# Two experts' V projections cut into halves and laid between the blocks of their K

## The chip, the cores and the metric

The kernel runs on all 8 cores of one Trainium2 chip, each core on 2 of the 16 images, with no exchange between cores. The metric is the time of one execution in microseconds (us) on the slowest core. A "pass" below is one matmul instruction as the hardware runs it: each fp32 matmul of the source appears in the trace as two passes, each with a weight load of its own.

## What is computed

A small vision transformer of two layers on 16 images with 36 tokens each and a model width D of 256. A token embedding, a linear-attention layer, a routed mixture of feed-forward experts and an attention over heads come first; the change does not touch them. The last stage is a mixture of four complete encoder layers ("experts"), and all four are computed for every token:

```python
def _encoder_layer(x, iw, ib, ow, ob, l1w, l1b, l2w, l2b, n1w, n1b, n2w, n2b):
    qkv = x @ iw.T + ib
    q, k, v = jnp.split(qkv, 3, axis=-1)      # 16 heads of 16
    attn = jax.nn.softmax(jnp.einsum('bhqd,bhkd->bhqk', q, k) / scale, axis=-1)
    o = jnp.einsum('bhqk,bhkd->bhqd', attn, v) ...
    x = _layernorm(x + o @ ow.T + ob, n1w, n1b)
    ff = jax.nn.relu(x @ l1w.T + l1b) @ l2w.T + l2b
    return _layernorm(x + ff, n2w, n2b)
gate_logits = x.mean(axis=1) @ gate_w.T + gate_b          # top 2 of 4, per image
h = h + jnp.einsum('be,ebsd->bsd', gate_weights * mask, expert_outs)
```

## The kernel before, in words

The program of every engine is an order written out by hand; engines meet at semaphores alone. What TensorE runs in the last stage is the list from line 1035 to line 1110, and an instruction that must wait holds up all that stand behind it on its engine.

The 72 tokens of a core stand transposed in `xt` (two blocks of 128 features by 72 tokens). For expert e, `project_k` (line 859) and `project_q` (873) make K and Q transposed, 128 features at a time: the weight block of 128x128 is stationary, `xt` with 72 columns streams, and two blocks of features are summed, so a call has 2 matmuls or 4 passes, and K as a whole 8 passes (recorded at line 867; Q at 881). V is made the other way round (`project_v`, line 898): a block of `xt` is stationary (128x72), 256 columns of the weight stream, 2 matmuls or 4 passes (recorded at line 563 in `project`). Expert e = 1 is the second one and e = 3 the fourth.

V must then stand three times one below the other over the partitions. For expert 0, `project_first_v` (887) gets that from TensorE itself: the stationary operand is `xt3`, the tokens of an image repeated three times (108 columns), one call for each of the 2 images, 4 passes each (recorded at line 891), into `a_bank[2]`. For experts 1 to 3 ScalarE copies V out of PSUM (`copy_v`, 1238, recorded at 1243), SyncE's queue sends six small DMAs that replicate it (`replicate_v`, 438, recorded at 445), and VectorE masks the copies into `v_stack` (`values`, 1500, recorded at 1511). SyncE also has the last two weight loads, `e3_up` and `e3_down`, behind `replicate_v(1)` in its queue.

The places in PSUM matter. V of expert 1 goes to `a_bank[0]`, V of expert 3 to `a_bank[2]` (`v_place`, 389). `transpose_probs` (926, recorded at 937) writes `a_bank[0]` too, so for expert 0 it waits not only for the exponentials but also for ScalarE to have copied V of expert 1:

```python
pe.wait_ge(exp_ready, e + 1)
if e == 0:
    pe.wait_ge(ev_copied, 1)
```

After the transposes come Q of expert 1, probabilities times V (`probs_values`, 942, recorded at 952), the scores of expert 1 (recorded at 920), the transposed output (959), and expert 0's output projection (`project_out`, 963, recorded at 968). From there a chain over VectorE and GpSimd, `attn_norm` (1544 to 1556) with the root at line 484, normalises the tokens; `transpose_z1` (recorded at 570) and `affine1` on ScalarE (1235) lead to the feed-forward part. Its up and down products are laid between each other (`up_down`, 979): a matmul of `up` (weight block of 128x128 stationary, 72 columns stream, line 992), then a matmul of `down` (`hid`, 128x72 stationary, 128 columns stream, line 1017), and so on.

The loop at 1066 goes over the experts. In its turn for e = 0 it also holds V, K and Q of expert 3, `gates_transposed` (1022, a transpose of 72x4, recorded at 1026) and `gated_bias` (1028, a matmul with 4 rows, recorded at 1032). The gates go over ScalarE (line 1277) between these two; the result of the second, on VectorE, becomes the start of the sum of all experts (1624). The latter comes ahead of `values(2)` on VectorE, and `probs_values(2)` waits for both. ScalarE's order is the list from 1249 to 1286, VectorE's from 1583 to 1631.

Of the kernel before, what the change touches and what calls it, by code (L numbers as in the profile page):

```python
# [12 lines left out]
P = 128  # L13
CORES = 8
IMAGES = 16
IMG = IMAGES // CORES
TOK = 36
T = IMG * TOK
D = 256
C = D // P  # L20
# [148 lines left out]
def build_tower(nc, patches, weights, biases, rows, residuals, router, gate, be2, constants, out):  # L169
# [4 lines left out]
    with ExitStack() as ctx:  # L174
# [34 lines left out]
        xt = sb("xt", [P, C, T])  # L209
# [144 lines left out]
        ek_full, eq_full, ev_full, ev_ready = (sem(n) for n in ("ek_full", "eq_full", "ev_full", "ev_ready"))  # L354
# [5 lines left out]
        o_full, o_ready, o_t_full, o_t_ready = (sem(n) for n in ("o_full", "o_ready", "o_t_full", "o_t_ready"))  # L360
# [8 lines left out]
        def weight(name, k, n, cols):  # L369

            at = place[name].start + k * n
            return w[:, at + cols.start:at + cols.stop]
# [16 lines left out]
        def v_place(e):  # L389
            return [a_bank[0], f_bank[0], a_bank[2]][e - 1][0:T, 0:D]  # L390
# [163 lines left out]
        def _(pe):  # L554
# [45 lines left out]
            for part in range(W1_PARTS):  # L600
                wait_weight(f"tok_w1{part}")
                for c in range(C):
                    for k in range(KW * part, KW * (part + 1)):
                        last = nc.tensor.matmul(tok_bank[c][:, 0:T], w[:, D * k + P * c:D * k + P * (c + 1)], xp[:, k],  # L604
                                                start=k == 0, stop=k == KP - 1)
# [184 lines left out]
            for k in range(C):  # L790
                for r, f in quarters:
                    nc.tensor.matmul(q_rest_bank[r], x_rest[:, k, r], weight("l1_qkv", k, 3 * D, f),
                                     start=False, stop=k == C - 1)
# [62 lines left out]
            norm_transposed()  # L856
            t.more(norm_t_ready, C)

            def project_k(e, c):

                wait_weight(f"e{e}_qkv")
                if e == 2:
                    pe.wait_ge(k_ready, C * e)
                if e == 3:
                    pe.wait_ge(scores_in, e)
                for k in range(C):
                    last = nc.tensor.matmul(k_place(e)[:, T * c:T * (c + 1)],
                                            weight(f"e{e}_qkv", k, 3 * D, slice(D + P * c, D + P * (c + 1))), xt[:, k],
                                            start=k == 0, stop=k == C - 1)
                if c == C - 1:  # L870
                    last.then_inc(ek_full, 1)

            def project_q(e, c):

                wait_weight(f"e{e}_qkv")
                if e == 2:
                    pe.wait_ge(q_ready, C * e)
                if e == 3:
                    pe.wait_ge(scores_in, e)
                for k in range(C):  # L880
                    last = nc.tensor.matmul(q_place(e)[:, T * c:T * (c + 1)],
                                            weight(f"e{e}_qkv", k, 3 * D, slice(P * c, P * (c + 1))), xt[:, k],
                                            start=k == 0, stop=k == C - 1)
                if c == C - 1:
                    last.then_inc(eq_full, 1)

            def project_first_v(i):

                pe.wait_ge(stacked, 1)
                for k in range(C):  # L890
                    last = nc.tensor.matmul(a_bank[2][0:STACK * TOK, D * i:D * (i + 1)],
                                            xt3[:, IMG * k + i].rearrange("p s t -> p (s t)"),
                                            weight("e0_qkv", k, 3 * D, slice(2 * D, 3 * D)),
                                            start=k == 0, stop=k == C - 1)
                if i == IMG - 1:
                    last.then_inc(first_v_full, 1)

            def project_v(e):

                if e == 2:  # L900
                    pe.wait_ge(gate_in, 1)
                if e == 3:
                    pe.wait_ge(o_ready, IMG * 2)
                wait_weight(f"e{e}_qkv")
                project(v_place(e), xt, f"e{e}_qkv", 3 * D, slice(2 * D, 3 * D)).then_inc(ev_full, 1)

# [115 lines left out]
            def gates_transposed():  # L1022

                pe.wait_ge(ev_copied, 3)
                pe.wait_ge(gate_ready, 1)
                nc.tensor.transpose(a_bank[2][0:EXPERTS, 0:T], gw[:], ident(tokens, T)).then_inc(gate_t_full, 1)

            def gated_bias():

                pe.wait_ge(gates_dma, 16 * 3)  # L1030
                pe.wait_ge(gate_t_ready, 1)
                nc.tensor.matmul(a_bank[2][0:T, 0:D], gw_t[:], be2_rows[:], start=True, stop=True).then_inc(base_full, 1)
# [3 lines left out]
                project_k(0, c)  # L1036
            for c in range(C):
                project_q(0, c)
            project_v(1)
            scores(0)  # L1040
            add_bias(f_bank[0][0:T, 0:EXPERTS], "gate_b")
            pe.wait_ge(means_ready, 1)
# [1 line left out]
                last = nc.tensor.matmul(f_bank[0][0:T, 0:EXPERTS], xm_t[:, c].rearrange("p i t -> p (i t)"), gt[:, c],  # L1044
                                        start=False, stop=c == C - 1)
            last.then_inc(logits_full, 1)
            project_first_v(0)
            project_first_v(1)
            project_k(1, 0)
            project_k(1, 1)  # L1050
            transpose_probs(0)
            project_q(1, 0)
            project_q(1, 1)
# [12 lines left out]
            for e in range(EXPERTS):  # L1066
                n = e + 1
                if n < EXPERTS:
                    probs_values(n)
                elif e:  # L1070
                    for c in range(C):
                        down(e - 1, FB - 3, c)
                if e:
                    up_down(e, 0, e - 1, FB - 2)
                    up_down(e, 1, e - 1, FB - 1)
                else:
                    up(e, 0)
                    up(e, 1)
                if n + 1 < EXPERTS:
                    scores(n + 1)  # L1080
                up(e, 2)
                if n < EXPERTS:
                    transpose_out(n)
                up_down(e, 3, e, 0)
                if e == 0:
                    project_v(3)
                up_down(e, 4, e, 1)
                if n < EXPERTS:
                    project_out(n)
                up_down(e, 5, e, 2)  # L1090
                if e == 0:
                    gates_transposed()
                    project_k(3, 0)
                    project_k(3, 1)
                up_down(e, 6, e, 3)
                if e == 0:
                    gated_bias()
                    project_q(3, 0)
                    project_q(3, 1)
                if n + 1 < EXPERTS:  # L1100
                    transpose_probs(n + 1)
                up_down(e, 7, e, 4)
                if n + 1 != EXPERTS:
                    for c in range(C):
                        down(e, 5, c)
                if n < EXPERTS:
                    transpose_z1(n)
# [5 lines left out]
        def _(act_e):  # L1113
# [90 lines left out]
            def queries(e):  # L1204
                act_e.wait_ge(eq_full, e + 1)
                if e == 0:
                    act_e.wait_ge(pads_zero, 2)
                for c in range(C):
                    a.activation(qt[:, e, c, 0:T], features(q_place(e), c), ACT.Identity, bias=bc(f"e{e}_bq", c)
                                 ).then_inc(q_ready, 1)  # L1210

            def exponentials(e):
                act_e.wait_ge(scores_in, e + 1)
                a.activation(ex[:], ex[:], ACT.Exp, scale=HD ** -0.5).then_inc(exp_ready, 1)  # L1214
# [23 lines left out]
            def copy_v(e):  # L1238
                act_e.wait_ge(ev_full, e)
                if e > 2:  # L1240

                    act_e.wait_ge(ev_dma, 16 * IMG * STACK * (e - 2))
                a.activation(v_tok[e % 2], v_place(e), ACT.Copy).then_inc(ev_copied, 1)

            def relu(e, j):
                act_e.wait_ge(eup_full, FB * e + j + 1)
                a.activation(hid[:, j], up_place(j), ACT.Relu, bias=bc(f"e{e}_b1", j)).then_inc(relu_ready, 1)  # L1247

            queries(0)
            copy_v(1)  # L1250
            exponentials(0)
            probs_t(0)
            queries(1)
            outputs_t(0)
# [7 lines left out]
            for e in range(EXPERTS):  # L1262
                n = e + 1
                relu(e, 0)
                relu(e, 1)
                relu(e, 2)
                if n < EXPERTS:
                    outputs_t(n)
                relu(e, 3)
                if n + 1 < EXPERTS:  # L1270
                    exponentials(n + 1)
                if e == 0:
                    copy_v(3)
                relu(e, 4)
                if e == 0:
                    act_e.wait_ge(gate_t_full, 1)
                    a.activation(gw_t[:], a_bank[2][0:EXPERTS, 0:T], ACT.Copy).then_inc(gate_t_ready, 1)
                relu(e, 5)
                relu(e, 6)
                if e == 0:  # L1280
                    queries(3)
                if n + 1 < EXPERTS:
                    probs_t(n + 1)
                relu(e, 7)
                if n < EXPERTS:
                    affine1(n)
# [415 lines left out]
```

## Time and profile before

| | |
|---|---|
| median of 3 runs | 136.72 us (136.69 to 136.82) |
| profiled execution | 136.43 us |
| its span on core 4, the slowest | 134.1 us (cores: 133.4 to 134.1) |
| TensorE busy with matmuls | 123.9 us, 92% of the span |
| VectorE, ScalarE, GpSimd busy | 71.5, 44.2, 30.5 us |

Times in the rows further down count from the start of the span of core 4. The chain of waits goes back from the last instruction, at each step to what released it or to the instruction ahead of it on its engine; its pieces run from the end of the piece before to their own end. In the timeline a start is that of the first instruction of a group; the ends of matmuls are modelled, and the next matmul can start before the end shown.

### The profile page before, as it was taken

The page shows a single profiled execution, that of the slowest core. Times are in us where ns is not written, and L with a number is a line of the kernel's source. Part 1 is how long each engine was busy: PE and PEld are TensorE (multiplying, and loading weights), DVE is VectorE, ACT ScalarE, POOL GpSimd, SP SyncE. Part 2 cuts the span into 40 slices and gives each one's busy share as a digit, 9 for nine tenths or more (in the row PEclk, how much of TensorE's full clock was granted, in tenths as well). Part 3 has the DMA queues.
Part 4 walks back from the last instruction along what each step waited for, and adds up shares of the span by engine and source line. Part 5 has one row for each costly group of instructions (what it writes and reads, how often), then busy time and mean ns, then how long its engine had stood idle before and what let it go on. Part 6 is the DMA issues. An engine that isn't in the chain of part 4 may idle for free.

```text
span 134.0 us, 3170 instructions; the slowest of 8 cores (133.4 to 134.1 us)
## 1 busy us (share of the span) xinstructions
PE 123.9 (92%) x1229; PEld 109.8 (82%) x1229; DVE 71.5 (53%) x195; ACT 44.2 (33%) x122; POOL 30.5 (23%) x47
## 2 busy tenths in 40 slices
PE   6999688999999999799999899979999999999970
PEld 6997466899889998579889779748889899998960
DVE  0003472600573557558682857879758686651522
ACT  3001821365361114211000125264446356525310
POOL 8301300100100000141910810033144017226201
PEclk9999999999999999999999999999999999999997
DMA  3999999999999999999999741297000100000000
GB/s 67 231 252 280 333 302 311 325 324 323 317 329 329 306 268 218 242 270 407 326 276 314 290 179 37 84 301 306 27 0 18 53 2 5 0 0 5 0 0 22
DMA packets 7583, 25.72 MB, mean 192 GB/s; under 512 B 1365, under 2 KB 2601, under 8 KB 6289
## 3 DMA queue, kind: packets, MB, share of 16 engines
q1 hardware_dynamic: 7280, 25.25, 60.9%
q10 hardware_dynamic: 290, 0.28, 0.7%
q8 instruction: 10, 0.16, 0.5%
q14 instruction: 3, 0.02, 0.1%
HBM read 24.79 MB, written 0.07 MB: 186 GB/s over the span
## 4 chain that ended last, share of the span: by engine, by line
PE 76%; DVE 10%; issue 6%; POOL 3%; ACT 2%; POOLq 0%; DVEq 0%; ACTq 0%
PE f_bank L576 10%; PE f_bank L992 7%; PE f_bank L1017 7%; PE a_bank L563 4%; PE f_bank L722 4%; PE f_bank L563 4%; POOL rstd L484 3%; PE a_bank L745 3%; PE a_bank L686 3%; PE a_bank L968 3%; DVE h L1411 2%; PE s_bank L745 2%; PE a_bank L604 2%; PE s_bank L920 2%; PE f_bank L675 2%
## 5 line engine op out<-in xcount | busy, mean ns | idle before, releaser
L484 POOL TENSOR_TENSOR rstd<-var_eps,minus_half 72x1 f32<-72x1 f32 x14 | 8.4, 603 | 87.6 <-DVE var_eps L1304 79.1
L992 PE MATMUL f_bank<-x,w 128*128 128x72 f32 x128 | 21.5, 260 | 0.2 <-ACT x L1235 0.2
L992 PEld LDWEIGHTS f_bank<-x,w 128*128 128x128 f32 x128 | 19.0, 191 | 1.4 <-issue 0.8
L576 PE MATMUL f_bank<-zeros 128*128 128x128 f32 x118 | 17.9, 308 | 1.1 <-DVE zeros L1339 1.1
L576 PEld LDWEIGHTS f_bank<-zeros 128*128 128x128 f32 x118 | 16.5, 218 | 2.0 <-DVE zeros L1339 1.1
L1017 PE MATMUL f_bank<-w,hid 128*72 128x128 f32 x96 | 17.6, 274 | 0.0
L1247 ACT ACTIVATE hid<-f_bank,bias 128x72 f32<-128x72 f32 x32 | 10.2, 319 | 14.7 <-PE f_bank L992 14.5
L722 PE MATMUL f_bank<-xt,w 128*128 128x72 f32 x72 | 11.4, 258 | 0.0
L722 PEld LDWEIGHTS f_bank<-xt,w 128*128 128x128 f32 x72 | 10.2, 191 | 0.0
L1302 DVE BATCH_NORM_STATS2 stats<-a_bank 72x6 f32<-72x256 f32 x4 | 1.7, 428 | 15.9 <-PE a_bank L686 7.4
L1017 PEld LDWEIGHTS f_bank<-w,hid 128*72 128x72 f32 x96 | 10.1, 145 | 0.0
L745 PE MATMUL a_bank<-w,scratch 128*72 128x128 f32 x40 | 7.2, 274 | 0.3 <-ACT scratch L1177 0.3
L1130 ACT ACTIVATE z<-centred,rstd 72x128 f32<-72x128 f32 x5 | 2.0, 401 | 13.2 <-POOL rstd L484 13.2
L1342 DVE BATCH_NORM_STATS2 stats<-a_bank 72x6 f32<-72x256 f32 x1 | 0.4, 428 | 11.0 <-PE a_bank L616 11.0
L563 PE MATMUL a_bank<-w,xt 128*72 128x256 f32 x20 | 5.2, 382 | 0.5 <-ACT xt L1163 0.5
L1177 ACT ACTIVATE scratch<-f_bank 128x144 f32<-128x144 f32 x9 | 2.5, 290 | 9.2 <-PE f_bank L722 9.2
L1411 DVE SCALAR_TENSOR_TENSOR h<-a_bank,gates,h 72x256 f32<-72x256 f32 x8 | 3.8, 480 | 2.8 <-PE a_bank L745 2.2
L745 PE MATMUL s_bank<-w,scratch 128*72 128x128 f32 x28 | 5.2, 274 | 0.0
L686 PE MATMUL a_bank<-w,hid 128*72 128x128 f32 x32 | 5.2, 273 | 0.0
L1017 PE MATMUL a_bank<-w,hid 128*72 128x128 f32 x32 | 5.1, 273 | 0.0
L745 PEld LDWEIGHTS a_bank<-w,scratch 128*72 128x72 f32 x40 | 4.3, 144 | 0.4 <-issue 0.4
L1214 ACT ACTIVATE scratch<-scratch 100x576 f32<-100x576 f32 x4 | 2.7, 683 | 5.0 <-DVE scratch L1528 5.0
(241 smaller groups left out, 251.8 us busy)
## 6 DMA issues: line engine op xcount, KB each, us to landing
w<-in_weights SPq DMA_DIRECT2D x10, 1024.0 KB, 20.9
w<-in_weights SPq DMA_DIRECT2D x6, 768.0 KB, 22.2
w<-in_weights SPq DMA_DIRECT2D x8, 512.0 KB, 18.2
w<-in_weights SPq DMA_DIRECT2D x12, 256.0 KB, 16.5
w<-in_residuals SPq DMA_DIRECT2D x5, 288.0 KB
w<-w SPq DMA_DIRECT2D x18, 36.0 KB
scratch<-in_patches ACTq DMA_DIRECT2D x1, 216.0 KB, 5.2
kc<-in_constants SPq DMA_DIRECT2D x1, 211.0 KB, 10.0
```

Source lines behind the costliest of these rows:

```text
L484: nc.gpsimd.tensor_tensor(rstd[:, n:n + 1], var_eps[:, n:n + 1], minus_half[:], ALU.pow).then_inc(rstd_ready, 1)
L563: last = nc.tensor.matmul(o, lhs[:, k], weight(name, k, n, cols), start=start and k == 0, stop=stop and k == kn - 1)
L576: nc.tensor.matmul(o[:, 0:P], zeros[:], zeros[:], start=True, stop=True)
L686: product = nc.tensor.matmul(total[:, f], hid[:, j], weight("l0_down", j, D, f), start=False, stop=j == FB - 1 and c == C - 1)
L722: last = nc.tensor.matmul(f_bank[e // 2 % 3][:, T * (e % 2):T * (e % 2 + 1)], weight(f"moe_up{g}", k, n * P, slice(P * j, P * (j + 1))), x ...
L745: product = nc.tensor.matmul((total if r < 0 else routed_place(r))[:, f], act_t[:, e], weight(f"moe_down{g}", j, D, f), start=r >= 0 and c ...
L968: product = nc.tensor.matmul(o, ot[:, k], weight(f"e{e}_out", k, D, slice(0, D)), start=k == 0, stop=k == C - 1)
L992: product = nc.tensor.matmul(up_place(j), weight(f"e{e}_up", k, FF, slice(P * j, P * (j + 1))), x1[:, k], start=k == 0, stop=k == C - 1)
L1017: product = nc.tensor.matmul(o[:, f], hid[:, j], weight(f"e{e}_down", j, D, f), start=j == 0 and c == 0 and not last, stop=j == FB - 1 and ...
L1214: a.activation(ex[:], ex[:], ACT.Exp, scale=HD ** -0.5).then_inc(exp_ready, 1)
L1247: a.activation(hid[:, j], up_place(j), ACT.Relu, bias=bc(f"e{e}_b1", j)).then_inc(relu_ready, 1)
L1411: v.scalar_tensor_tensor(h[:], routed_place(r), gates[:, r:r + 1], h[:], ALU.mult, ALU.add).then_inc(residual_ready if r == ROUTED - 1 els ...
```

## The change

V of experts 1 and 3 is no longer one product of 256 columns. Each matmul is split into two of 128 columns, and each of these four is placed behind one matmul of the same expert's K. Expert 1: V leaves its place ahead of expert 0's scores, and the first of the two `project_first_v` calls takes that place; ScalarE's copy of V moves behind the exponentials of expert 0. Expert 3: V leaves its place behind `up_down(0, 3)` and goes between K's matmuls two places later; `gates_transposed` moves behind `up_down(0, 6)`, and `gated_bias` behind Q of expert 3; ScalarE's copy of V and of the gates move to match. The wait of `transpose_probs(0)` stays as it is.

```diff
-            def project_k(e, c):
+            def project_k(e, c, v_of=None):
...
                     last = nc.tensor.matmul(k_place(e)[:, T * c:T * (c + 1)],
                                             weight(f"e{e}_qkv", k, 3 * D, slice(D + P * c, D + P * (c + 1))), xt[:, k],
                                             start=k == 0, stop=k == C - 1)
-                if c == C - 1:
-                    last.then_inc(ek_full, 1)
+                    if c == C - 1 and k == C - 1:
+                        last.then_inc(ek_full, 1)
+                    if v_of is not None:
+                        project_v_half(v_of, c, k)
...
+            def project_v_half(e, k, f):
+
+                if e == 3 and k == 0 and f == 0:
+                    pe.wait_ge(o_ready, IMG * 2)
+                half = slice(P * f, P * (f + 1))
+                last = nc.tensor.matmul(v_place(e)[:, half], xt[:, k],
+                                        weight(f"e{e}_qkv", k, 3 * D, slice(2 * D + P * f, 2 * D + P * (f + 1))),
+                                        start=k == 0 and f == 0, stop=k == C - 1 and f == C - 1)
+                if k == C - 1 and f == C - 1:
+                    last.then_inc(ev_full, 1)
...
-            project_v(1)
+            project_first_v(0)
             scores(0)
             add_bias(f_bank[0][0:T, 0:EXPERTS], "gate_b")
...
-            project_first_v(0)
             project_first_v(1)
-            project_k(1, 0)
-            project_k(1, 1)
+            project_k(1, 0, 1)
+            project_k(1, 1, 1)
             transpose_probs(0)
...
                 up_down(e, 3, e, 0)
-                if e == 0:
-                    project_v(3)
                 up_down(e, 4, e, 1)
                 if n < EXPERTS:
                     project_out(n)
                 up_down(e, 5, e, 2)
                 if e == 0:
-                    gates_transposed()
-                    project_k(3, 0)
-                    project_k(3, 1)
+                    project_k(3, 0, 3)
+                    project_k(3, 1, 3)
                 up_down(e, 6, e, 3)
                 if e == 0:
-                    gated_bias()
+                    gates_transposed()
                     project_q(3, 0)
                     project_q(3, 1)
+                    gated_bias()
...
             queries(0)
+            exponentials(0)
             copy_v(1)
-            exponentials(0)
             probs_t(0)
...
+                relu(e, 4)
+                relu(e, 5)
                 if e == 0:
                     copy_v(3)
-                relu(e, 4)
+                relu(e, 6)
                 if e == 0:
                     act_e.wait_ge(gate_t_full, 1)
                     a.activation(gw_t[:], a_bank[2][0:EXPERTS, 0:T], ACT.Copy).then_inc(gate_t_ready, 1)
-                relu(e, 5)
-                relu(e, 6)
-                if e == 0:
                     queries(3)
```

## Rows read from the trace of the kernel before

**Rows 1.** The page: busy time by engine, granted clock in 40 slices.

```profile
PE 123.9 (92%) x1229; PEld 109.8 (82%) x1229; DVE 71.5 (53%) x195; ACT 44.2 (33%) x122; POOL 30.5 (23%) x47
...
PEclk9999999999999999999999999999999999999997
```

**Rows 2.** Chain of waits, 77 to 82 us: start, us, what.

```profile
77.40 0.87 PE a_bank L563 x4
...
79.40 1.82 PE a_bank L891 x8
81.21 0.84 PE f_bank L867 x8
```

**Rows 3.** Chain of waits, 86 to 91 us.

```profile
86.64 0.88 PE a_bank L968 x4
...
90.43 0.32 PE a_bank L570 x2
```

**Rows 4.** Timeline, 77 to 88 us: start, us, engine, line, operation, idle before.

```profile
77.23 1.03 PE L563 MATMUL a_bank<-w,xt 128*72 128x256 f32 x4
...
78.30 0.38 ACT L1243 ACTIVATE w<-a_bank 72x256 f32<-72x256 f32 x1 [0.28 <-PE a_bank L563]
78.71 4.68 SPq L445 DMA_DIRECT2D w<-w  x6
...
80.59 0.68 ACT L1214 ACTIVATE scratch<-scratch 100x576 f32<-100x576 f32 x1 [1.91 <-DVE scratch L1528]
...
81.89 0.68 PE L937 MATMUL a_bank<-kc,scratch 100*108 100x100 f32 x6
...
87.54 0.42 DVE L1548 TENSOR_TENSOR w<-a_bank,w 72x256 f32<-72x256 f32 x1 [0.45 <-PE a_bank L968]
```

**Rows 5.** Chain of waits, 121 to 122.5 us.

```profile
121.44 0.42 ACT x L1235
121.86 0.14 issue
121.99 0.41 PE f_bank L992 x2
```

**Rows 6.** Chain of waits, 94 to 101.5 us.

```profile
94.68 0.86 PE a_bank L563 x4
...
97.59 0.18 PE f_bank L992 x2
97.77 0.22 PE f_bank L1017 x2
97.99 0.07 PE a_bank L1026
98.05 0.93 PE s_bank L867 x8
...
99.82 0.58 PE a_bank L1032 x2
100.40 1.04 PE s_bank L881 x8
```

**Rows 7.** Timeline, 88 to 104 us.

```profile
88.74 0.69 DVE L1511 TENSOR_TENSOR scratch<-w,kc 108x512 f32<-108x512 f32 x1
...
96.00 0.76 DVE L1528 TENSOR_TENSOR scratch<-s_bank,mx 100x576 f32<-100x576 f32 x1
...
100.78 0.95 DVE L1511 TENSOR_TENSOR scratch<-w,kc 108x512 f32<-108x512 f32 x1
...
103.27 0.67 PE L952 MATMUL a_bank<-scratch 108*36 108x48 f32 x24
```

**Rows 8.** DMA issues, 75 to 134 us: form, count, KB each, median us to landing.

```profile
w<-in_weights SPq DMA_DIRECT2D x2, 1024.0 KB, 8.4
```

**Rows 9.** Timeline of SyncE's DMA issues, 105 to 111 us: the third replication's last ones.

```profile
104.29 2.23 SPq L445 DMA_DIRECT2D w<-w  x3
```

**Rows 10.** Busy time by stretch behind it: engines, granted clock, DMA share, GB/s.

```profile
107.50:110.00 2.50, 2.50 (x23) 2.25 (x22) 2.17 (x5) 1.50 (x5) 0.20 (x1) 1.00 0.00 0
```

More of the change, by code:

```diff
@@ L901, in project_v @@
                     pe.wait_ge(gate_in, 1)
-                if e == 3:
-                    pe.wait_ge(o_ready, IMG * 2)
                 wait_weight(f"e{e}_qkv")
```

## The prediction

> **What bounds the kernel now.** I read the page first: TensorE is busy 92% of the span, at a granted clock of 0.9 or more in every slice until the last [rows 1], so the full 2.4 GHz holds throughout and what counts is the order and width of TensorE's instructions. Then I read the chain of waits through the last stage. Around both places of the change it runs over TensorE alone, instruction behind instruction [rows 2, 6]. Between them it leaves TensorE once: from expert 0's output projection over VectorE to the transposes of the normalised tokens [rows 3, 4]. VectorE sat idle for 0.45 us until that projection was done [rows 4], so whatever delays TensorE ahead of it delays the whole chain by as much. A microsecond lost or saved ahead of 86 us, or in the stretch from 94 to 101 us, therefore reaches the end, unless some other wait takes it up. Last I read the timeline of ScalarE, VectorE and the DMA queue at those places for such waits [rows 4, 7].
>
> **Part 1: halves between the blocks of K, by themselves.** The trace of before holds this very pattern. A matmul of `up` has a stationary 128x128 and 72 streamed columns, as K has; a matmul of `down` has a stationary 128x72 and 128 streamed columns, as half a V has. Laid alternately, the pair takes 0.18 + 0.22 = 0.40 us [rows 6]. An expert's K and V become four such pairs: 4 x 0.40 = 1.60 us. Apart, V took 0.87 us and K 0.84 us for expert 1 [rows 2], 0.86 and 0.93 us for expert 3 [rows 6]. So the gain is 1.71 - 1.60 = 0.11 us and 1.79 - 1.60 = 0.19 us. Bounds: if the pairs ran as the separate kinds do, K as 0.84 and four halves as 4 x 0.22 = 0.88, there would be losses of 0.01 and 0.02 us; gains of up to 0.15 and 0.23 if a pair took a hundredth less. I take the pair, since its shapes are the same.
>
> One rule speaks against this part. The Trainium skill, "TensorE: Matmul & The Clock Gate", section "The mechanism" in its part on packing, says that a weight load overlaps a running matmul only where the row groups differ, and its section "LDWEIGHTS" gives columns divided by 1.2 in ns, so 60 ns for 72 columns. Halving adds four such loads to each V, all in the same row group; by the rule the two experts would cost an estimated 8 x 0.06 = 0.48 us more. The trace speaks against it: the two passes of a `down` take 0.22 us with their loads, just half of what two of V's four passes take at twice the columns (0.87 / 2 = 0.44) [rows 2, 6], so no load shows.
>
> **Part 2: first V ahead of the scores.** One call of `project_first_v` takes 1.82 / 2 = 0.91 us, and it takes the slot of V's 0.87 us [rows 2]: 0.04 us longer there, nothing gained, for the two calls cost the same in both orders. Its stationary operand, the repeated tokens, is made by VectorE right behind `xt`, ahead of K of expert 0's masks, which the scores wait for anyway.
>
> **Part 3: the wait that the change adds.** `transpose_probs(0)` writes the bank where V of expert 1 lies, and waits until ScalarE has copied it. Before, that copy ran at 78.30 us, 3.6 us ahead of the transposes at 81.89 [rows 4]: free. Now V's last matmul is the instruction right ahead of the transposes. Step by step: `project_first_v(1)` ends at 79.40 + 0.04 + 0.91 = 80.35; the four pairs end at 81.95. ScalarE started its copy 0.04 us after V's modelled end (77.23 + 1.03 = 78.26, then 78.30) and took 0.38 us [rows 4]: it ends at 82.37. It is free by then, the exponentials being done at 80.59 + 0.68 = 81.27 [rows 4]. From ScalarE's end to TensorE's next start the trace shows 0.14 us [rows 5]: the transposes start at 82.51 in place of 81.89, **0.62 us later**, with part 1's 0.11 us already spent. Bounds for this wait: the copy alone without the passing on, 0.44 us; a tenth more at either hand-over, 0.8 us.
>
> Behind the waiting instruction stand Q of expert 1, probabilities times V, the scores of expert 1 and the output projection of expert 0, all on TensorE in one line; ScalarE's and VectorE's steps between them start from TensorE's results and move along. The chain of waits passes from one TensorE group to the next up to the projection's end at 87.52 [rows 3], with no piece on another engine in between. I carry the 0.62 us in full to the end.
>
> Past SyncE's queue: `replicate_v(1)` starts when the copy ends, at 82.4 in place of 78.71. Its six issues take 4.68 us [rows 4] and end at 87.1. The issues of the third replication ended at 104.29 + 2.23 = 106.52, and from 107.50 on no DMA engine was busy [rows 9, 10]: 1.0 us. So the copies are there at about 88.1, and VectorE wants them at 88.74 + 0.62 = 89.36 [rows 7]. It is covered with 1.2 us to spare; past that it would cost directly, since the normalised tokens stand behind it on VectorE. `e3_up` and `e3_down` are issued 3.7 us later and land 8.4 us after [rows 8], near 96; their first use is at 121.99 [rows 5]. Replication 2 queues behind them and lands near 97, wanted at 100.78 [rows 7]: covered.
>
> **Part 4: expert 3 in the loop.** V leaves its 0.86 us slot, so the next groups come that much earlier: the pairs of K and V would start at 97.99 - 0.86 = 97.13. K of expert 3 needs VectorE to have read the scores, done at 96.00 + 0.76 = 96.76 [rows 7]: covered by 0.4 us. The pairs end at 98.73, the copy of V at 98.73 + 0.04 + 0.38 = 99.15, and one `up_down` of 0.80 us runs over it before `gates_transposed` at 99.53: covered, by 0.24 us after the passing on. On ScalarE the copy now stands ahead of a relu whose input that `up_down` makes only around 99.3, so it holds up nothing; GpSimd's order does not change. `gated_bias`, behind Q, ends around 99.53 + 0.07 + 0.93 + 0.58 = 101.1 where it ended at 100.40 [rows 6]; the sum's start and `values(2)` on VectorE are 0.7 us later, so the 0.95 us of `values(2)` end near 102.4, while probabilities times V want them at 103.27 - 0.2 = 103.1 [rows 7]: covered by 0.7 us. The narrow gates matmuls lengthen what follows (Q, behind one, takes 1.04 us where K takes 0.93 [rows 6]); moved, they do it to other neighbours. Between saving that 0.11 and paying it once more I take zero. So this part gains 0.19 us, bounds 0.05 to 0.35.
>
> **The sum.** + 0.62 - 0.19 = + 0.43 us. Against the profiled execution, 136.43 + 0.43 = 136.86 us; the median of the runs shown stands 0.29 us above that execution, so the forecast for the median is 136.72 + 0.43 = **137.15 us**, 0.3% slower. About 0.2% (0.27 us) is what a measurement of this kernel can tell from no change.
>
> **Rivals.**
> *The wait is taken up (faster).* If the 0.62 us fell into idle time of TensorE, only the gains of parts 1 and 4 would be left: 0.11 + 0.19 = 0.30 us, 136.42 us. The place is there: TensorE is idle while VectorE normalises, ahead of the transposes at 90.43. It decides as soon as over half of the wait is absorbed before the output projection. Against it: that idle time lies behind the projection, not ahead, and VectorE waited 0.45 us for it [rows 4]. Chance 0.09.
> *Wait and gains nearly cancel.* The wait at its low end of 0.44 us and expert 3 at its high end of 0.35 us leave + 0.1 us, 136.8 us. For it: two hand-overs are known to 0.1 us only. Chance 0.20.
> *The loads show.* By the skill's rule above the pairs would cost more. As a mechanism here: four more loads each hold up a half. From rows, the bound is a K that stays at 0.84 and 0.93 and halves that take 0.88: no gain for either expert, and a sum of 0.62 + 0.12 + 0.02 = + 0.76 us, 137.5 us. By the page's 0.48 us it would be 136.72 + 0.43 + 0.48, an estimated 137.6 us. Against it stands the measured pair. Chance 0.04.
> *Copies of V late.* If replication takes 1.2 us longer than the third one did, each further tenth lies in front of the normalised tokens: at 0.3 us beyond it, 137.45 us. Against it: the queue holds nothing else at that time. Chance 0.03.
>
> **How the numbers follow.** The forecast has the rest, 0.64. Slower by over 0.2% is the forecast with the last two rivals, 0.71; within 0.2% is the second, 0.20; faster the first, 0.09. The range starts at 136.7, which leaves out most of the first rival, and ends at 137.5, the row bound of the third.
>
> **What would show it.** In the profile after: the group of line 937 at 81.9 us starts near 82.5, with idle time of TensorE ahead of it put down to ScalarE's line 1243; that copy at about 82.0; pairs of K and V at 0.40 us; the output projection of expert 0 and the normalisation 0.6 us later than before; the transposes of expert 2 only 0.4 us later. Wrong would be a group of line 937 that starts before 82.1, or a normalisation that starts at the old time after a late projection.

## The result

| | before | after |
|---|---|---|
| median of 12 runs each | 136.74 us | 137.25 us |
| ratio of the runs | | 1.0038 (95%: 1.0026 to 1.0049) |
| profiled execution | 136.43 us | 136.97 us |

The change makes the kernel 0.4% slower, 0.52 us by the ratio; the forecast was 137.15 us against 136.72, 0.43 us. The ratios, here and below, leave out disturbed executions, here one of the 12 of each kernel. TensorE has 8 passes more and is busy 0.1 us longer; its granted clock is 0.9 or more in every slice up to the last, as in [rows 1]. The page of after, busy time by engine and the granted clock in 40 slices:

```profile
PE 124.0 (92%) x1237; PEld 110.3 (82%) x1237; DVE 71.1 (53%) x195; ACT 44.4 (33%) x122; POOL 30.1 (22%) x47
...
PEclk9999999999999999999999999999999999999996
```

The chain of waits of after (start, us, what) answers to [rows 2] and [rows 4]. Line 867 is K, 905 half a V, 893 the replicated first V, 1251 ScalarE's copy of V, 948 the transposes of the probabilities:

```profile
79.60 0.95 PE a_bank L893 x4
80.55 0.17 PE f_bank L867 x2
80.72 0.22 PE a_bank L905 x2
...
81.74 0.18 PE f_bank L867 x2
81.92 0.23 PE a_bank L905 x2
82.15 0.02 issue
82.17 0.39 ACT w L1251
82.56 0.14 issue
82.70 0.70 PE a_bank L948 x6
```

The pairs take 0.40 us, as in [rows 6]. Then the chain leaves TensorE, which it did not do here before: 0.02 us to ScalarE, 0.39 for the copy, 0.14 back. The wait that the forecast added is there, piece by piece.

The timeline of after at the same place (start, us, engine, line, operation, idle before and who ended it), with the two queues that could have turned the wait into something worse:

```profile
82.58 4.64 SPq L445 DMA_DIRECT2D w<-w  x6
...
82.70 0.70 PE L948 MATMUL a_bank<-kc,scratch 100*108 100x100 f32 x6 [0.56 <-ACT w L1251]
...
88.36 0.42 DVE L1555 TENSOR_TENSOR w<-a_bank,w 72x256 f32<-72x256 f32 x1 [0.45 <-PE a_bank L979]
...
89.57 0.69 DVE L1518 TENSOR_TENSOR scratch<-w,kc 108x512 f32<-108x512 f32 x1
```

The replication of V starts right behind the copy, and the masking of its result on VectorE (line 1518) starts without idle time, as it did in [rows 7]: covered. VectorE still waits 0.45 us for the output projection, the same as in [rows 4]: so the projection is late, and the normalisation with it.

The chain of waits of after through the loop answers to [rows 3] and [rows 6]:

```profile
87.46 0.88 PE a_bank L979 x4
...
91.26 0.32 PE a_bank L570 x2
...
97.95 0.19 PE s_bank L867 x2
98.15 0.22 PE a_bank L905 x2
...
99.56 0.18 PE f_bank L1003 x2
...
100.36 0.07 PE a_bank L1037
100.42 0.89 PE s_bank L883 x8
101.31 0.58 PE a_bank L1043 x2
101.89 0.66 PE a_bank L948 x6
```

V and K of the fourth expert take 99.56 - 97.95 = 1.61 us, where they took 0.86 + 0.93. Q behind the gates' transpose takes 0.89 where it took 1.04 behind `gated_bias`. Two more lines of the chain of before stand against these:

```profile
98.98 0.22 PE f_bank L992 x2
...
101.44 0.52 PE a_bank L937 x6
```

The `up` matmul behind K (line 992, now 1003) took 0.22 us and takes 0.18 behind half a V. The transposes took 0.52 us and take 0.66 now that they stand behind `gated_bias`.

Absolute starts don't compare well, since the cores begin the last stage up to 1.7 us apart from each other in one run. From the first matmul of K of expert 0 on, though, all cores of a run agree within 0.02 us (0.08 us at the end of the last column). So this table, worked out from the traces as the start of each group minus the start of that matmul (median of the cores), is used for everything below; the normalised tokens start where VectorE begins to write them:

```
                            before  after  only_fourth only_second free_bank whole_v q_first third_warm
transposes, expert 0          6.50   7.13     6.50        7.13        6.41     7.26    7.26     6.41
probs x V, expert 0           7.98   8.63     7.98        8.63        7.89     8.75    8.45     7.89
output projection, expert 0  11.08  11.73    11.08       11.73       10.99    11.85   11.40    11.38
normalised tokens, expert 0  14.48  15.14    14.48       15.13       14.39    15.26   14.81    14.79
transposes, expert 2         25.88  26.25    25.60       26.54       25.51    26.37   25.92    25.90
probs x V, expert 2          27.88  28.29    27.64       28.53       27.55    28.41   27.96    27.94
last addition on VectorE     56.13  56.54    55.89       56.79       55.80    56.67   56.22    56.19
```

Before to after: + 0.63 us at the transposes of expert 0, + 0.65 at the output projection, + 0.66 at the normalised tokens, + 0.41 from expert 2's probabilities times V to the end. That is the forecast of + 0.62, then - 0.19, as + 0.65 and - 0.24.

### The profile page after: what moved, and what is told of

Read it like the earlier page. It is cut to its first block, busy times and chain, and to the rows that moved or that the text cites. A ratio compares the mean times of both kernels' runs of the same rounds, so it can differ in the third digit from the quotient of the medians.

```text
span 134.6 us, 3185 instructions; the slowest of 8 cores (133.5 to 134.7 us)
## 1 busy us (share of the span) xinstructions
PE 124.0 (92%) x1237; PEld 110.3 (82%) x1237; DVE 71.1 (53%) x195; ACT 44.4 (33%) x122; POOL 30.1 (22%) x47
## 4 chain that ended last, share of the span: by engine, by line
PE 76%; DVE 10%; issue 6%; POOL 3%; ACT 2%; POOLq 0%; DVEq 0%; ACTq 0%
PE f_bank L576 10%; PE f_bank L1003 7%; PE f_bank L1028 7%; PE f_bank L722 4%; PE f_bank L563 4%; POOL rstd L484 3%; PE a_bank L745 3%; PE a_bank L686 3%; PE a_bank L979 3%; PE a_bank L563 3%; DVE h L1418 2%; PE a_bank L604 2%; PE s_bank L745 2%; PE s_bank L931 2%; PE f_bank L675 2%
## 5 line engine op out<-in xcount | busy, mean ns | idle before, releaser
L1418 DVE SCALAR_TENSOR_TENSOR h<-s_bank,gates,h 72x256 f32<-72x256 f32 x7 | 3.4, 480 | 1.9 <-PE s_bank L745 1.5
```

Of the source, the lines that this page charges most:

```text
L1418: v.scalar_tensor_tensor(h[:], routed_place(r), gates[:, r:r + 1], h[:], ALU.mult, ALU.add).then_inc(residual_ready if r == ROUTED - 1 els ...
```

## The experiments

Theory: the wait costs 0.62 us and reaches the end, the pairs give back 0.11 and 0.19. Rivals: the weight loads of the halves cost; the wait is absorbed; the late copies of V cost.

**The fourth expert alone.** Everything of the second expert as before:

```diff
-            project_first_v(0)
+            project_v(1)
             scores(0)
...
+            project_first_v(0)
             project_first_v(1)
-            project_k(1, 0, 1)
-            project_k(1, 1, 1)
+            project_k(1, 0)
+            project_k(1, 1)
...
+            copy_v(1)
             exponentials(0)
-            copy_v(1)
```

> Only the fourth expert's half of the change; the second expert's V, first V and ScalarE's copy stand as before. Theory (the wait ahead of the transposes costs 0.62 us, the halves of the fourth expert give back 0.19): 0.2 us faster than before, 0.7 us faster than the changed kernel; K and V in four pairs of 0.40 us, the transposes of line 948 for expert 2 starting 0.2 to 0.3 us earlier, counted from K of expert 0. Rival (the weight loads of the halves are what costs): pairs of over 0.44 us and a time 0.2 us or more above before.

Ratio to before 0.9991 (0.9981 to 1.0002), 136.61 us: a gain that the times alone can't tell from none, but the table can: the last addition is 0.24 us earlier, on every core. The transposes of expert 2 start 0.28 us earlier, as expected.

**The second expert alone.** V of the fourth whole again, the gates' two products and ScalarE's copies back in their places:

```diff
                 up_down(e, 3, e, 0)
+                if e == 0:
+                    project_v(3)
...
-                    project_k(3, 0, 3)
-                    project_k(3, 1, 3)
+                    gates_transposed()
+                    project_k(3, 0)
+                    project_k(3, 1)
                 up_down(e, 6, e, 3)
                 if e == 0:
-                    gates_transposed()
+                    gated_bias()
                     project_q(3, 0)
                     project_q(3, 1)
-                    gated_bias()
...
```

> Only the second expert's half of the change; V of the fourth, the gates and their copies stand as before. Theory: the whole loss and more, 0.6 us slower than before, 0.2 us slower than the changed kernel, with the transposes of expert 0 0.6 us later counted from K of expert 0 and everything behind them later by the same. Rival (the wait is taken up and the loss comes from the loop): as fast as before, within 0.2 us.

Ratio 1.0049 (1.0034 to 1.0063), 137.42 us; + 0.66 us at the end of the table. The two parts add up: + 0.66 - 0.24 = + 0.42, and the whole change shows + 0.41. So the loss comes from the second expert alone, and nothing between the two parts gives or takes.

**A free bank.** This version takes away what the transposes wait for. V of the second expert goes to the unused half of the bank of the gate logits; VectorE's read of the logits then waits for the copy:

```diff
-            return [a_bank[0], f_bank[0], a_bank[2]][e - 1][0:T, 0:D]
+            return [f_bank[0][0:T, D:2 * D], f_bank[0][0:T, 0:D], a_bank[2][0:T, 0:D]][e - 1]
...
-                if e == 0:
-                    pe.wait_ge(ev_copied, 1)
-                else:
+                if e:
                     pe.wait_ge(attn_taken, e)
...
             dve.wait_ge(logits_full, 1)
+            dve.wait_ge(ev_copied, 1)
```

> The changed kernel with V of the second expert in columns 256 to 511 of the bank of the gate logits, so that the transposes of expert 0 need not wait for ScalarE's copy; the copy itself, its place and the late replication stay. Theory: the wait of 0.6 us goes and both gains stay: 0.7 us faster than the changed kernel, 0.3 us faster than before; transposes of expert 0 start 0.1 us earlier than before, counted from K of expert 0. Rival (the late copies and the weight loads behind them cost, not the transposes): as slow as the changed kernel, within 0.2 us.

Ratio 0.9983 (0.9973 to 0.9992), 136.53 us: 0.17% faster than before, and 0.74 us less than after at the end of the table (55.80 against 56.54). The chain of waits of this kernel, around the transposes (line 945):

```profile
82.21 0.22 PE f_bank L905 x2
82.43 0.52 PE a_bank L945 x6
82.95 0.87 PE f_bank L883 x8
```

Half a V, transposes, Q, one behind the other on TensorE; the transposes start 0.09 us earlier than before. The copy starts at the same 6.61 us behind the first K as in after, and the replication and the loads behind it are just as late: they cost nothing. The rival that blamed them falls. This is the version that beats both.

**V whole, in the same place.**

```diff
-            project_k(1, 0, 1)
-            project_k(1, 1, 1)
+            project_k(1, 0)
+            project_k(1, 1)
+            project_v(1)
             transpose_probs(0)
```

> The changed kernel with V of the second expert undivided, right behind its K and right ahead of the transposes. Theory: the wait stays and the pairs' gain of 0.11 us goes: 0.1 to 0.2 us slower than the changed kernel, 0.6 us slower than before. Rival (halving costs through its extra weight loads): 0.1 us or more faster than the changed kernel.

Ratio 1.0041 (1.0026 to 1.0055), 137.28 us; against after + 0.12 to 0.13 us in the table, from the transposes on to the end. The chain of waits of this kernel:

```profile
80.65 0.84 PE f_bank L867 x8
81.49 0.88 PE a_bank L563 x4
...
82.39 0.39 ACT w L1252
...
82.92 0.70 PE a_bank L948 x6
```

K and V apart take 0.84 + 0.88 = 1.72 us, in pairs 81.92 + 0.23 - 80.55 = 1.60. Halving gains 0.12 us, its four additional weight loads included, and the same wait stands behind both. What costs is the place, not the halves.

**Something else in the wait.** Q of the second expert ahead of the transposes:

```diff
-            transpose_probs(0)
             project_q(1, 0)
             project_q(1, 1)
+            transpose_probs(0)
```

> The changed kernel with Q of the second expert ahead of the transposes of expert 0 in place of behind them, so that its 0.87 us fill the wait for ScalarE's copy. Theory: the transposes no longer wait, but ScalarE's two copies of their result, 1.3 us from the start of the transposes, now stand bare ahead of probabilities times V: these start 0.1 us later than in the changed kernel, which is 0.5 us slower than before. Rival (one filler is as good as another): the wait is gone, 0.4 us or more faster than the changed kernel.

Here the theory missed. Ratio 1.0009 (0.9998 to 1.0021), 136.94 us; 0.32 us faster than after at the end of the table, so the rival was nearer, though the wait did move as the theory had it. The timeline of this kernel (line 948 is the transposes, 1226 the first of ScalarE's two copies of them, 963 probabilities times V, 883 Q, 1217 ScalarE's copies of Q):

```profile
82.28 1.01 PE L883 MATMUL f_bank<-xt,w 128*128 128x72 f32 x8
...
83.12 0.68 PE L948 MATMUL a_bank<-kc,scratch 100*108 100x100 f32 x6
83.67 0.50 ACT L1226 ACTIVATE scratch<-a_bank 108x400 f32<-108x400 f32 x1 [0.81 <-PE a_bank L948]
...
84.29 0.52 ACT L1217 ACTIVATE qt<-f_bank,bias 128x72 f32<-128x72 f32 x2
84.32 0.67 PE L963 MATMUL a_bank<-scratch 108*36 108x48 f32 x24 [0.51 <-ACT scratch L1226]
...
84.95 0.64 PE L883 MATMUL f_bank<-xt,w 128*128 128x72 f32 x4
```

The expectation let probabilities times V wait for both of ScalarE's copies, 1.3 us. They wait for the first at their start and for the second four groups later, so they start 84.32 - 83.12 = 1.20 us behind the transposes, and TensorE idles 0.51 us there, no more than it did ahead of the transposes in after. That is 0.1 us of the miss, which is 0.28 in all (expected 0.1 later than in after, measured 0.18 earlier). The other 0.17 lies in the transposes: the expectation's figures put them at 8.63 + 0.1 - 1.3 = 7.43 us, and they start at 7.26, ahead of Q's modelled end (82.28 + 1.01 = 83.29 in the timeline, where they start at 83.12).

The start of probabilities times V (8.45 for 8.63) is 0.18 us of the gain. The rest is a second hand-over. Q of the third expert (84.95) may overwrite the bank only when ScalarE has taken Q of the second, 84.29 + 0.52 = 84.81, and starts 0.14 us behind that, as it does in every trace here. That copy comes earlier in this version, for Q was made earlier. In after, and in before, the same hand-over sat hidden in an idle time of 0.11 us that the profile puts down to nothing.

**The third expert as well.** On the version with the free bank:

```diff
+                if e == 2 and k == 0 and f == 0:
+                    pe.wait_ge(gate_in, 1)
...
-            project_k(2, 0)
+            project_k(2, 0, 2)
             project_out(0)
-            project_k(2, 1)
+            project_k(2, 1, 2)
             transpose_probs(1)
-            project_v(2)
             transpose_z1(0)
```

> The version with the free bank, and V of the third expert in halves between the blocks of its K as well, in place of its own slot behind the transposes of expert 1. Theory (a gain counts only where TensorE sets the end): half of that V now stands ahead of the output projection of expert 0 and delays it by 0.35 us, while the slot that it leaves lies in TensorE's idle time before the normalised tokens: 0.35 us slower than the version with the free bank, level with the kernel before. Rival (pairs pay wherever they lie): 0.1 us faster than the version with the free bank.

Ratio 1.0286 (1.0267 to 1.0305), 140.74 us: much slower than either side had it. On the one core whose clock stayed up, core 3, the last addition is at 56.20 us behind the first K, 0.40 us later than with the free bank, as the theory has it (0.35). On the other seven it is at 59.3 to 60.9. The clock row of the page of its slowest core; TensorE's timeline there; and its busy time by stretch (the last three numbers are granted clock, DMA share and GB/s):

```profile
PEclk9999999999999999999999999965599999999999
```

```profile
88.37 0.68 PE L947 MATMUL a_bank<-kc,scratch 100*108 100x100 f32 x6
90.67 0.32 PE L570 MATMUL a_bank<-kc,z 72*128 72x72 f32 x2 [1.62 <-DVE z L1561]
```

```profile
88.70:90.60 1.90, 0.35 (x5) 0.14 (x2) 1.43 (x5) 0.99 (x3) 0.95 (x1) 1.00 0.66 198
...
91.50:100.00 8.50, 8.50 (x63) 7.74 (x59) 4.99 (x16) 2.95 (x9) 1.25 (x2) 0.50 0.62 193
...
102.00:104.00 2.00, 2.00 (x23) 2.00 (x22) 0.90 (x4) 0.51 (x2) 0.84 (x2) 1.00 0.00 0
```

With V gone from its slot TensorE stands idle for 1.62 us ahead of the normalised tokens, where it was 0.81 us in before; right behind it the granted clock is 0.50, the 1.2 GHz level, and only past 100 us it is 1.00 again. From the transposes of the normalised tokens to those of expert 2 this core takes 15.3 us, core 3 takes 10.6. Yet core 3 had the same 1.62 us of idle time. Over the six executions the mean granted clock of 33 of the 48 cores was 0.98 or less; with the free bank it was 0.992 or more on every core of all twelve. So the fall came with the pause, but not with every pause; what spared the other cores stays open.

**Zeros in the empty slot.** Was it the idle time? Four products of zeros, 8 passes, go where V stood:

```diff
             transpose_probs(1)
+            stay_warm(a_bank[2], "third")
             transpose_z1(0)
```

> The version with the third expert's V in halves too, with four products of zeros (8 passes, 0.9 us) put into the slot that this V left, behind the transposes of expert 1. Theory (the 1.6 us in which TensorE stands idle there is what lets the granted clock fall): the clock stays at its upper level on all cores, and what is left is the 0.4 us by which the output projection is late against the version with the free bank: 0.1 us slower than the kernel before, within 0.2 us. Rival (the halves or the load of the chip, not the idle time, take the clock down): the clock falls to half again behind 90 us, and the time stays 3% above before.

Ratio 1.0000 (0.9981 to 1.0019), 136.84 us. The clock row of its page, and its timeline:

```profile
PEclk9999999999999999999999999999999999999997
```

```profile
89.34 1.08 PE L576 MATMUL a_bank<-zeros 128*128 128x128 f32 x8
91.12 0.32 PE L570 MATMUL a_bank<-kc,z 72*128 72x72 f32 x2 [0.71 <-DVE z L1562]
```

The idle time is down to 0.71 us, no core falls to the lower level in this stretch, and the end stands at 56.19 in the table, 0.39 us behind the free bank. Nothing reads the products. With them in the pause, the halves still in place, the fall is gone. One thing was not held fixed: these executions are from another chip than those with the pause, and that the chips differ in this is not ruled out; the kernel before took 136.86 us on this one, 136.77 on the other.

## Why the prediction was right

**The sum.** Forecast + 0.43 us, measured + 0.41 in the traces and 0.38% (0.26 to 0.49) in the times. The ratio's 0.52 us is a little more than the traces of the last stage hold; what lies ahead of the first K differs by core and run by more than that. That the sum came out within 0.02 us of the traces is in part luck: each part by itself measured + 0.66 and - 0.24 for a forecast of + 0.62 and - 0.19, and the two misses went against each other.

**The wait.** Forecast + 0.62 at the transposes, measured + 0.63; its parts were read off the same copy in its old place and another hand-over from ScalarE to TensorE (0.04 + 0.38 + 0.14 forecast, 0.02 + 0.39 + 0.14 measured). That it is carried in full was argued from VectorE's 0.45 us of waiting; shown by the second expert alone, + 0.66 at the end, and by the free bank, which takes it back. One premise was not quite so: between the transposes and the output projection TensorE does depend on another engine, for Q of the third expert waits for ScalarE's copy of Q of the second. It cost the forecast nothing, since that copy starts from TensorE's own result and moved along.

**The pairs.** Taken from a pattern of `up` and `down` with the same shapes, 0.40 us each: measured 0.40. Gains of 0.11 and 0.19 forecast; 0.12 measured for the second expert against V whole. The weight loads of after, by the view of line 905 (ns: least, median, most):

```profile
L905 PEld LDWEIGHTS a_bank<-w,xt x16: 145/145/145, 80.5 to 99.2; 128*72 128x72 f32 x16
```

Such a load takes 0.145 us and not the 0.06 us of the estimate, yet two passes of K and two of half a V, with a load each, take 0.40 us together, and against V whole the four additional loads do not show. By the Trainium skill's rule that a weight load overlaps running matmuls only where the row groups differ ("TensorE: Matmul & The Clock Gate", section "The mechanism") the halves should have cost; the traces speak against it in this form. The same section also lets a load run ahead into a background weight buffer, which would agree; no run here shows where the loads go.

**The fourth expert.** The term with the larger miss, 0.19 us for 0.24. Behind K's narrow passes the first `up` matmul took 0.22 us, behind half a V it takes 0.18, which saves 0.04 that the forecast left out. The order of the gates' products came out as the zero that was taken for it: Q saves 0.15, the transposes pay 0.14. All the covers named there held: copy, gates and `values(2)` delay nothing in the table. One was thinner than forecast, by the timeline of after:

```profile
96.83 0.76 DVE L1535 TENSOR_TENSOR scratch<-s_bank,mx 100x576 f32<-100x576 f32 x1
...
97.79 0.36 PE L867 MATMUL s_bank<-xt,w 128*128 128x72 f32 x2
```

VectorE has read the scores at 97.59 and K of the fourth expert starts at 97.79: 0.20 us, not 0.4, and 0.06 with a hand-over of 0.14 us, as TensorE has behind VectorE ahead of the transposes of line 570. The forecast had set a piece of the chain, which begins at a modelled end, against a time of the timeline.

**The rivals.** The wait taken up: no, see the second expert. Wait and gains nearly cancelling: neither came to its bound (0.66 against 0.44 us, 0.24 against 0.35). The loads: no, see V whole. Copies of V late: no, see the free bank, where they are as late and the kernel is faster than before.

## What to carry to other kernels

When an instruction moves, look at who reads its result and what waits for that reader; here 0.1 us of better packing brought a result up against a wait whose round trip over a second engine costs 0.55 us. Here the wait was not for the data but for the place: moving the result to another bank kept the packing and removed the wait. Laying matmuls with a wide stationary block and few streamed columns between matmuls of the opposite shape saved 0.12 us of 1.72 here. That is worth having only where TensorE sets the end; elsewhere the work that moves away may have been filling a pause.

## What was not expected of the hardware

With a pause of 1.62 us of TensorE, twice the 0.81 us of before, the granted clock went from 1.00 to 0.50 on seven of eight cores and the kernel came out 2.9% slower, over seven times what the change itself costs; with 1.08 us of products of zeros in the pause, on another chip, it stayed at 1.00. A matmul that looked hidden behind a chain on VectorE was thus worth keeping there. The Trainium skill, "TensorE: Matmul & The Clock Gate", section "HAM oscillation — how this bites in real kernels", has pauses of TensorE lower its clock. The traces agree with that much, 0.50 right behind the pause, on most cores: core 3 had the same pause and stayed at 1.00.
